# Other layout of the attention stacks, other engine and pacing for the padding transfers

## The diff under test

The stacks get another layout. A key block now holds two heads: row 4d' + g (d' counts the 32 rows of the two heads, g the place in hi, hi, lo) at every fourth partition, 96 rows of 128, and the queries are held twice, once for each head, with the other head's rows left zero. So one 4 KB piece brings one row for the four units of a half. A half of the query stacks takes 6 transfers of 64 KB, a half of the key stacks 3 of 128 KB; the columns of wq and wk are reordered on the host so that the rows come out in this order. The number and the sizes of the matmuls stay. The 64 padding transfers move from SyncE's queue to POOL: 4 at first, then 2 each time another unit of two heads has its scores (30 times).

```diff
-STACK = 3 * HD
-STACK_DMAS = 16 * 6
-HALF = NH // 2
-FILLS = (6, 14, 6, 14, 6, 12, 6)
+TURNS = 3
+ROW_STEP = 4
+STACK_DMAS = 16 * 3 * TURNS
+HALF = PAIRS // 2
+FIRST_FILLS, STEP_FILLS = 4, 2
...
-    parts = nc.dram_tensor("parts", [2, 2, NH, HD, SEQ], fp32, kind="Internal").ap()
+    parts = nc.dram_tensor("parts", [2, 2, DC, P, SEQ], fp32, kind="Internal").ap()
...
-            qs, ks = (esb(n, [P, NH, SEQ], fp32r) for n in ("q_stack", "k_stack"))
+            qs = esb("q_stack", [P, 2, PAIRS, SEQ], fp32r)
+            ks = esb("k_stack", [P, PAIRS, SEQ], fp32r)
...
-            sp.wait_ge(s_padrow, 1)
-
-            def fill(first, n):
-
-                with sp.Fori(first, first + n) as e:
-                    sp.dma_start(routed[bass.ds(e * REG, CAP), :].rearrange("(p t) d -> p (t d)", p=PT),
-                                 pad_rows[0:PT, :, :].rearrange("p t d -> p (t d)")).then_inc(prefill_done, 16)
...
-                    sp.dma_start(parts[i].rearrange("v (c h) d t -> (h d) v c t", c=DC),
+                    sp.dma_start(parts[i].rearrange("v c p t -> p v c t"),
                                  qkp[i][:, :, :].bitcast(fp32).rearrange("p v (c t) -> p v c t", c=DC)).then_inc(qk_out[i], 16)
 
             def stacks(b, half):
 
                 held( s0_done, unit(b - 1, (half + 1) * PAIRS // 2))
-                heads = slice(half * HALF, (half + 1) * HALF)
-                for i, (dst, vs) in enumerate(((qs, (0, 1, 0)), (ks, (0, 0, 1)))):
-                    held( qk_out[i], b * 16 + 16)
-                    if isinstance(b, int) and b == 0:
-                        sp.wait_ge(s_empty, i + 1)
-                    for g, v in enumerate(vs):
-                        sp.dma_start(dst[g * HD:(g + 1) * HD, heads, :].bitcast(fp32),
-                                     parts[i, v, heads].rearrange("h d t -> d h t")).then_inc(stacks_in[half], 16)
-
-            firsts, peeled = [sum(FILLS[:i]) for i in range(len(FILLS))], len(FILLS) // 2
-            fill(0, FILLS[0])
+                cols = slice(half * HALF, (half + 1) * HALF)
+
+                held( qk_out[0], b * 16 + 16)
+                if isinstance(b, int) and b == 0:
+                    sp.wait_ge(s_empty, 1)
+                for g, v in enumerate((0, 1, 0)):
+                    for r in range(2):
+                        sp.dma_start(qs[r * P // 2 + g:(r + 1) * P // 2:ROW_STEP, r, cols, :].bitcast(fp32),
+                                     parts[0, v, half, r * P // 2:(r + 1) * P // 2, :]
+                                     .rearrange("(d s) t -> d s t", s=HALF)).then_inc(stacks_in[half], 16)
+                held( qk_out[1], b * 16 + 16)
+                if isinstance(b, int) and b == 0:
+                    sp.wait_ge(s_empty, 2)
+                for g, v in enumerate((0, 0, 1)):
+                    sp.dma_start(ks[g:P:ROW_STEP, cols, :].bitcast(fp32),
+                                 parts[1, v, half].rearrange("(d s) t -> d s t", s=HALF)).then_inc(stacks_in[half], 16)
+
             parts_out(0)
             stacks(0, 0)
             stacks(0, 1)
-            for b in range(peeled):
-                fill(firsts[2 * b + 1], FILLS[2 * b + 1])
-                parts_out(b + 1)
-                stacks(b + 1, 0)
-                fill(firsts[2 * b + 2], FILLS[2 * b + 2])
-                stacks(b + 1, 1)
-            with sp.Fori(peeled, NB - 1) as b:
+            with sp.Fori(0, NB - 1) as b:
                 parts_out(b + 1)
                 stacks(b + 1, 0)
                 stacks(b + 1, 1)
...
+            pool.wait_ge(s_padrow, 1)
+
+            def fill(first, end):
+
+                with pool.Fori(first, end) as e:
+                    pool.dma_start(routed[bass.ds(e * REG, CAP), :].rearrange("(p t) d -> p (t d)", p=PT),
+                                 pad_rows[0:PT, :, :].rearrange("p t d -> p (t d)")).then_inc(prefill_done, 16)
+
+            fill(0, FIRST_FILLS)
             pool.wait_ge(bias_ready, 1)
             pool.wait_ge(s_x0, 16)
             pool.wait_ge(s_xrest, 16)
             for b in range(NB):
                 pool.tensor_tensor(xb[:, b * QT:b * QT + QT, :], xall[:, b * QT:b * QT + QT, :],
                                    bos[:, :].unsqueeze(1).broadcast_to([P, QT, D]), ALU.add).then_inc(xb_ready, 1)
+            for i, e in enumerate(range(FIRST_FILLS, NE, STEP_FILLS)):
+                pool.wait_ge(s0_done, i + 1)
+                fill(e, e + STEP_FILLS)
             pool.wait_ge(prefill_done, 16 * NE)
...
-                    pe.matmul(late[:, h * SEQ:(h + 1) * SEQ], qs[:, 2 * s + h, P:SEQ], ks[:, 2 * s + h, :],
+                    pe.matmul(late[:, h * SEQ:(h + 1) * SEQ], qs[:, h, s, P:SEQ], ks[:, s, :],
                               start=(h == 0), stop=False)
```

More of the change, by code:

```diff
@@ L399, in _ @@
         def _(pool):
-            for stack in (qs, ks):
-                pool.memset(stack[:, :, :].bitcast(fp32).rearrange("p h t -> p (h t)"), 0.0).then_inc(s_empty, 1)
+            pool.memset(qs[:, :, :, :].bitcast(fp32).rearrange("p r s t -> p (r s t)"), 0.0).then_inc(s_empty, 1)
+            pool.memset(ks[:, :, :].bitcast(fp32).rearrange("p s t -> p (s t)"), 0.0).then_inc(s_empty, 1)
             for i, (part, whole) in enumerate(zip(split, raw)):
@@ L527, in score_pair @@
                 for h in range(2):
-                    pe.matmul(ps_s0[:, h * P:(h + 1) * P], qs[:, 2 * s + h, 0:P], ks[:, 2 * s + h, 0:P],
+                    pe.matmul(ps_s0[:, h * P:(h + 1) * P], qs[:, h, s, 0:P], ks[:, s, 0:P],
                               start=(h == 0), stop=False)
@@ L1210 @@
     experts = np.concatenate([w13t, np.transpose(w2, (0, 2, 1))], axis=2)
-    bq, bk = a["L0_attn_bq"].reshape(DC, P), a["L0_attn_bk"].reshape(DC, P)
+    order = np.arange(D).reshape(DC, PAIRS // 2, 2, HD).transpose(0, 2, 3, 1).reshape(-1)
+    bq, bk = a["L0_attn_bq"][order].reshape(DC, P), a["L0_attn_bk"][order].reshape(DC, P)
     p = np.arange(P)
@@ L1223 @@
         "x": a["L0_attn_x"].reshape(T, D),
-        "wq": a["L0_attn_wq"].T, "wk": a["L0_attn_wk"].T, "wv": a["L0_attn_wv"].T, "wo": a["L0_attn_wo"].T,
+        "wq": a["L0_attn_wq"][order].T, "wk": a["L0_attn_wk"][order].T, "wv": a["L0_attn_wv"].T, "wo": a["L0_attn_wo"].T,
         "bqk": np.stack([*bq, *bk], axis=1), "bv": np.stack([*a["L0_attn_bv"].reshape(DC, P)], axis=1), "bo": a["L0_attn_bo"][None, :],
```

## The program it belongs to

```python
q = (x @ wq.T + bq).reshape(B, S, H, hd)          # B 8, S 256, H 16, hd 16
k = (x @ wk.T + bk).reshape(B, S, H, hd)
scores = einsum('bqhd,bkhd->bhqk', q, k) / sqrt(hd), causal
attn = softmax(scores) @ v
x = x + attn @ wo.T + bo                           # of layernorm(x)
logits = layernorm(x) @ gate_w.T                   # 64 experts, top 8
for each expert e:  acc += c[:, e] * ((silu(x @ w13_e[:128].T) * (x @ w13_e[128:].T)) @ w2_e.T)
```

## Where the time went without the edit

| | before |
|---|---|
| median of 3 runs | 669.64 us (669.06 to 675.34) |
| the profiled execution | 672.44 us, span 670.6 us |
| busy share of the span: PE, DVE, ACT, POOL | 69%, 68%, 57%, 53% |
| granted TensorE clock, mean | 0.862 of full speed |
| padding transfers | 64, 462 KB each, 11.4 us from issue to landing |
| stack transfers | 96, 128 KB each |

### Profiler output for the unedited kernel

The page is one execution under the profiler, slowest core; times in us unless marked ns, Lnnn a source line. Parts: engine busy times, 40 slices in busy tenths (PEclk is TensorE's granted clock), DMA queues, the critical chain, the costliest instruction groups (busy, mean ns, idle before and its releaser), DMA issues.

```text
span 670.6 us, 13357 instructions
## 1 busy us (share of the span) xinstructions
PE 463.7 (69%) x3577; PEld 423.2 (63%) x3577; DVE 456.6 (68%) x1262; ACT 383.2 (57%) x1159; POOL 353.0 (53%) x338
## 2 busy tenths in 40 slices
PE   2377956768879798762299897899899789861000
PEld 1276846657768686641299897798889788850000
DVE  5345654848887878667378777687778777751877
ACT  2265754748778687641278776677678677730000
POOL 6320000007766446377777787877777777773000
PEclk9867877979898998885599999989899999995555
DMA  8999999999787879263699897888888788834996
GB/s 278 233 325 264 308 337 245 390 247 240 216 218 207 169 215 165 97 240 130 223 313 294 273 289 247 259 273 275 266 277 294 251 268 282 273 116 184 387 351 235
DMA packets 74560, 170.23 MB, mean 254 GB/s; under 512 B 12841, under 2 KB 38876, under 8 KB 72480
## 3 DMA queue, kind: packets, MB, share of 16 engines
q1 hardware_dynamic: 57072, 129.97, 65.7%
q0 software_dynamic: 17456, 39.89, 17.8%
HBM read 89.00 MB, written 86.17 MB: 261 GB/s over the span
## 4 chain that ended last, share of the span: by engine, by line
DMA 30%; issue 10%; DVE 9%; PE 7%; POOL 5%; ACT 2%; POOLq 1%; SPq 0%; DVEq 0%; ACTq 0%
DMA pairs<-osb,tok 23%; POOL pairs L431 4%; DMA rows<-pairs 3%; DMA xall<-pairs 2%; PE bank L661 2%; ACT pr L779 2%; POOL routed L422 1%; PE bank L511 1%; DVE osb L1157 1%; DVE xlo L1122 1%; DVE nm L989 1%; PE bank L671 1%; DMA routed<-rows,slots 1%; DVE wlo L1127 1%; PE bank L555 1%
## 5 line engine op out<-in xcount | busy, mean ns | idle before, releaser
L431 POOL DMA_INDIRECT pairs<-osb,tok x192 | 205.8, 1072 | 58.5 <-issue 55.8
L422 POOL DMA_INDIRECT routed<-rows,slots x128 | 125.5, 981 | 182.7 <-DMA routed<-pad_rows 113.4
L779 ACT ACTIVATE pr<-bank,nm 128x256 f32<-128x256 f32 (+1 forms) x256 | 103.9, 417 | 84.6 <-DVE nm L989 83.0
L989 DVE TENSOR_REDUCE nm<-bank 128x2 f32<-128x512 f32 x64 | 44.1, 690 | 70.5 <-PE bank L530 69.7
L661 PE MATMUL bank<-xhi,whi 128*128 128x336 f32 x256 | 88.2, 344 | 0.0
L661 PE MATMUL bank<-xhi,wlo 128*128 128x336 f32 x256 | 82.6, 323 | 0.0
L661 PE MATMUL bank<-xlo,whi 128*128 128x336 f32 x256 | 82.5, 322 | 0.0
L671 PE MATMUL bank<-cst,xt 112*128 112x112 f32 x384 | 51.3, 272 | 45.0 <-DVE xlo L1122 25.0
L671 PEld LDWEIGHTS bank<-cst,xt 112*128 112x128 f32 x384 | 41.2, 147 | 51.8 <-DVE xlo L1122 26.6
L856 ACT CAST hhi<-hT 128x336 fp32r<-128x336 f32 x64 | 30.3, 473 | 62.6 <-DVE hT L1141 60.0
L1122 DVE TENSOR_TENSOR xlo<-bank,xhi 128x336 fp32r<-128x336 f32 x128 | 58.6, 498 | 10.4 <-ACT xhi L833 10.3
(11 more groups left out here) (168 smaller groups left out, 1239.8 us busy)
## 6 DMA issues: line engine op xcount, KB each, us to landing
routed<-pad_rows SPq DMA_DIRECT2D x64, 462.0 KB, 11.4
xt<-routed SPq DMA_DIRECT2D x64, 462.0 KB, 4.6
wexp<-experts_dram SPq DMA_DIRECT2D x65, 384.0 KB, 3.6
xall<-pairs SPq DMA_DIRECT2D x8, 1024.0 KB, 7.0
rows<-pairs SPq DMA_DIRECT2D x8, 1024.0 KB, 7.2
q_stack<-parts SPq DMA_DIRECT2D x48, 128.0 KB
k_stack<-parts SPq DMA_DIRECT2D x48, 128.0 KB
parts<-q_parts SPq DMA_DIRECT2D x8, 512.0 KB, 4.7
```

The lines of the kernel that those rows point to most:

```text
L422: pool.indirect_dma_start(out=routed, out_offset=bass.IndirectOffsetOnAxis(ap=slots[:, t, k:k + 1], axis=0), in_=rows[:, t, :], in_offset= ...
L431: pool.indirect_dma_start(out=pairs, out_offset=bass.IndirectOffsetOnAxis(ap=tok[k][0:PT, j:j + 1], axis=0), in_=osb[k][0:PT, j, :], in_of ...
L779: last = act.activation(dst[s % 2][:, h, :], src[:, h * n:(h + 1) * n], ACT.Exp, bias=nm[:, s % 2, maxima + h:maxima + h + 1], scale=1.0, ...
L989: dve.reduce_max(nm[:, s % 2, 0:2], ps_s1[s % 2][:, :].rearrange("p (h k) -> p h k", h=2), axis=AX.X, negate=True).then_inc(nm1_ready, 1)
```

## Timing with the edit

New time over old: 1.018, so slower.

The changed kernel is slower: 683.11 us median of 4 runs (680.57 to 688.87), the kernel before 671.48 us beside it, 11.6 us less; the ratio is 1.018 (95% interval 1.0091 to 1.0269, all of it above 1).

What follows compares the result with a forecast made beforehand. It took PE's 31.3 us of stack waits in the attention's first half as the cost to remove, with POOL's scatters capping the gain at 30 us: 669.6 less about 25, so 645 us, range 628 to 660.

Steps and rivals of the forecast that it cites:

- "no longer queue behind": Attention's first half, SyncE's queue: with the padding moved out, 22 to 30 of PE's 31.3 us stack wait come back.
- "a few" us of sharing: DMA engines stay nearly full until the padding has landed; sharing them loses a few us of the gain.
- The other term: PE's first score matmuls: 22 to 30 of the 31.3 us waited for key stacks, in four waits, come back.
- The ceiling on POOL: Scatters wait for all padding, begin near 150 us; last transfer not ahead of about 294 us, at most 30 us gained.
- the forecast's own count: POOL: the last chain leaves 114 scatters behind it at a pitch of 1.26 us, 144 us.
- The other side: 4 KB padding packets alternate with the parts' 1 KB: stacks late in first four batches, padding ends 15 us later; about 680 us.
- A lower granted clock: First-half attention: clock 0.76 between 100 and 120 us, 1.00 between 220 and 240; a few us more gained from it.

## Looking back

### Why the prediction was wrong

The forecast was 645 us, 628 to 660, from 669.6 us before; measured were 683.11 us.

**The main cause.** The padding, moved from SyncE's queue to POOL's at two transfers with each unit of two heads, fills the DMA engines while the stacks have to be loaded, and SyncE's queue, which carries the stacks, gets the smaller part of them: 16.4% of the engines' time against 82.9% in one batch's load. The parts of q then land after 6.9 to 8.4 us in the second to fifth batch, where without padding they take 3.0 us; an issue of a query stack transfer takes some 2 us and not 0.59 us; and from the first store to the last issue of a half's load pass 24.1 us in the second batch, where without padding they are 9.5 us. A batch takes 38 to 39 us while the padding runs, 35 to 38 us in the kernel before. With the padding held back until the attention's end the batches took 27.7 to 31.0 us, and with one transfer a unit 28.1 to 31.0 us. So it is the rate that does it, not the queue as such. By the sizes, two transfers of 462 KB per unit of about 3.6 us ask for 263 GB/s, and 2.5 MB of parts and stacks per batch of 29 us for some 90 GB/s: 353 GB/s together. The kernel moved 329 GB/s where its DMA engines were full (97 to 111 us), and 261 GB/s over the stretch from 52 to 92 us, in a part of which PE stood still. With one transfer a unit the demand is 222 GB/s, and 240 GB/s were moved in the same stretch.

**The step that failed: that stacks which "no longer queue behind" the padding bring 22 to 30 of the 31.3 us of waiting back, for "a few" us of sharing.** The first half of the step held: in the second to fourth batch the first stack transfer was issued 8.5, 8.1 and 7.0 us after the store of the parts, against 10.8, 15.7 and 15.9 us before, 2 to 9 us sooner. The term that was mis-sized is the sharing. The forecast saw that the DMA engines would stay nearly full, and booked a few us in all; but issuing the stacks of one half took 15.6, 15.4 and 14.8 us in these batches against 2.7 us before, some 12 us more in each, of which 2 to 3 us came back between the last issue and the first scores. PE's wait went from 31.3 us up to 42.3 us, and a fifth batch was held up too, as the padding's last transfer was issued at 176 us and not at 142 us. The term should have been worked out from demand against what the DMA engines had been seen to move; the DMA share of 1.10 between 100 and 120 us, in the trace of before, said that there was nothing to spare.

The other term was too large as well. Of the 31.3 us, 10.8 us are the first batch's stop, and this one stayed in every run, between 8.1 and 15.2 us: with the padding held back, but for the 4 transfers at the start, PE still waited 12.2 us there and nowhere else. How much of this first stop comes from padding is not shown, as every run had some of it ahead of the first load or beside it. But that run got only 19.1 us of the wait back, less than the 22 to 30 us that the forecast counted on.

**The ceiling on POOL.** The forecast took the padding to end near 150 us, as before. But its pace hangs on the units, and the units were held up by it: with batches of 39 us, the 30th unit came at about 176 us, and the first scatter at 184.9 us. POOL's wait for rows, 27.6 us before, shrank to 9.0 us. The late start still did not set the end: POOL had caught up by 298.8 us, where it waited 8.7 us for rows, and from there it scattered without a gap of over 0.3 us, the last batch's rows coming just as it was free for them. But no slack was left. By an estimate from the forecast's own count, 114 scatters at 1.26 us after 184.9 us, the last transfer could not have started ahead of about 328.5 us even with a faster attention, later than the 323.82 us of before.

**The other side.** The forecast named the way in which the kernel would get slower, padding packets between those of the parts, stacks late in each of the first batches, about 680 us, and gave it 7 chances in 100. The time came out so, and the stacks were late in these batches. The larger part of the delay was not the parts on their way out, though: in the second batch the first stack issue came 8.5 us after the store, against 3.9 us without padding, while issuing the half's stacks took 15.6 us against 5.6 us. The first scatter came 34 us later, not some 15 us. That packets take turns one by one is not shown: with each padding transfer cut into rows of a third of the length, the kernel still moved the same number of packets of each size. The Trainium skill states such turns ("DMA: Bandwidth & Descriptors", section "Queues, rings and completion order": each DMA engine goes round its queues packet by packet); the trace agrees in so far as the queue with the shorter packets got the smaller share, but the counts in one full stretch, 1042 against 566 packets, are not equal. The page's packet holds several descriptors, and no run here shows whether the packets that the profile counts are these.

**The layout.** The forecast gave the longer pieces no term of their own. Without padding they hardly have one: with the padding held back, the last batch's first scores came at 241.5 us with the new layout and at 243.0 us with the old. Beside the padding it depends on the queue. With the padding on POOL the new layout softens the loss (683.11 us with it, 690.15 us without). With the padding left on SyncE's queue, in the groups of before, it costs as much as the whole change, 681.5 us (ratio 1.0174): PE waited 43.5 us for the stacks, the 18 transfers hold SyncE for 11.4 us and not for 6.6 us, and the padding behind them moved at 329 GB/s and not at 410 GB/s, so that a group of 14 took 19.13 us to issue and not 11.07 us. Why the padding moved and issued more slowly is measured and not explained, so the new layout's own cost has no shown cause.

**What held.** A lower granted clock goes with the waits: 0.66 and 0.74 of full speed, between its two levels of 1.2 and 2.4 GHz, in the stretches with PE at 8.32 and 10.39 us of 20, and 1.00 in those with 18.22 and 19.05 us. Without the waits the attention does run in batches of 28 to 30 us, as the undisturbed batches of before had shown (29.0 us for the fifth). And the attention's delay reaches the end, 14.17 us at the scatters that the experts wait for.

### What to carry to other kernels

Taking a bulk transfer out of the queue of an urgent one helps only if the DMA engines then have time left: add up what all queues ask for per step of the pace and hold it against the GB/s of a full stretch (329 GB/s in this kernel). Here one transfer a unit (222 GB/s asked for) disturbed nothing and two (353 GB/s) cost 10 us a batch. A wait that is to come back must also be split by its places first: a third of this one, the first batch's stop, stayed in every run. A bulk transfer whose pace hangs on the work that it holds up finishes late as well, and what waits for it must be in the sum.

### What was not expected of the hardware

An issue on SyncE's queue is not a fixed cost: a 64 KB transfer took 0.59 us to issue without padding beside it and some 2 us while POOL's padding ran at two transfers a unit. Longer pieces did not make the issue cheaper: 128 KB in 1 KB pieces took 0.43 us, 64 KB in 4 KB pieces 0.59 us. The same 462 KB padding transfers, alone on the same queue, moved at 410 GB/s in the kernel before and at 329 GB/s with only the stacks' layout changed, though both kernels moved them at 412 to 414 GB/s ahead of the first stacks. And halving the padding's pace did not halve the delay but removed it.
